# One block for the second layer's combine, its layer norm and the attention, with unused transposes on TensorE

**Trace summary.** The page is one execution under the profiler, slowest core; times in us unless marked ns, Lnnn a source line. Parts: engine busy times, 40 slices in busy tenths (PEclk is TensorE's granted clock), DMA queues, the critical chain, the costliest instruction groups (busy, mean ns, idle before and its releaser), DMA issues. The chain is left out here.

```text
span 1843.2 us, 28919 instructions
## 1 busy us (share of the span) xinstructions
PE 1682.9 (91%) x10260; PEld 834.5 (45%) x10261; DVE 1076.0 (58%) x2341; ACT 699.5 (38%) x1417; POOL 476.6 (26%) x537
## 2 busy tenths in 40 slices
PE   5599998499999658999999999999899999999999
PEld 2344444266566323444444444444344444444444
DVE  6888886222222268878878887788564333334332
ACT  5334423122222246665666666666331111111000
POOL 3010111577787423234224322222000000000000
PEclk7599999799999869999999999999899999999999
DMA  6353560555545540001001001000101000000001
GB/s 199 101 175 106 177 205 22 191 184 177 170 164 166 183 153 24 1 13 36 1 1 36 13 1 70 2 1 1 47 23 46 24 23 23 24 0 1 1 35 58
DMA packets 68426, 132.61 MB, mean 72 GB/s; under 512 B 15184, under 2 KB 25808, under 8 KB 66768
## 3 DMA queue, kind: packets, MB, share of 16 engines
q1 hardware_dynamic: 56832, 88.25, 14.2%
q0 software_dynamic: 11472, 42.74, 7.1%
HBM read 88.75 MB, written 42.21 MB: 71 GB/s over the span
## 5 line engine op out<-in xcount | busy, mean ns | idle before, releaser
L1930 POOL TENSOR_SCALAR p<-p,rinv 128x512 f32<-128x512 f32 x256 | 184.8, 734 | 424.1 <-DVE rinv L2136 424.1
L2073 ACT ACTIVATE p<-psS,nmx 128x512 f32<-128x512 f32 x256 | 173.5, 682 | 137.5 <-DVE nmx L2140 137.4
L2145 DVE TENSOR_TENSOR pT<-psT,pT 128x512 f16<-128x512 f32 x256 | 174.8, 683 | 43.6 <-ACT pT L2066 43.6
L1605 ACT ACTIVATE f_silu<-f_psG 128x512 f32<-128x512 f32 x64 | 38.2, 597 | 398.2 <-PE f_psU L155 398.2
L1649 DVE SCALAR_TENSOR_TENSOR f_silu<-f_psU,f_silu 128x512 f32<-128x512 f32 x64 | 44.3, 691 | 219.1 <-ACT f_silu L1605 219.1
L2066 ACT ACTIVATE pT<-psT 128x512 f16<-128x512 f32 x256 | 138.9, 595 | 79.3 <-PE psT L1973 76.5
L2140 DVE TENSOR_REDUCE nmx<-psS 128x1 f32<-128x512 f32 x256 | 163.8, 681 | 3.7 <-PE psS L1959 1.8
L1959 PE MATMUL psS<-K,Q 64*128 64x512 f16 x768 | 106.5, 383 | 1.0 <-ACT p L2073 1.0
L1973 PE MATMUL psT<-ident,p 64*128 64x64 f32 x2048 | 92.3, 230 | 16.0 <-DVE pT L2145 16.0
L1973 PEld LDWEIGHTS psT<-ident,p 64*128 64x128 f32 x2048 | 75.5, 140 | 67.6 <-issue 60.0
L153 PE MATMUL f_psG<-xT_later,f_w 128*128 128x512 f16 x256 | 98.0, 383 | 7.5 <-DVE f_w L1582 7.5
(11 more groups left out here) (324 smaller groups left out, 3584.8 us busy)
## 6 DMA issues: line engine op xcount, KB each, us to landing
e_raw<-in_w_e POOLq DMA_DIRECT2D x18, 768.0 KB, 4.6
expert_inputs<-zeros SPq DMA_DIRECT2D x8, 1280.0 KB, 6.3
e_x<-expert_inputs SPq DMA_DIRECT2D x39, 256.0 KB, 2.8
expert_outputs<-e_y SPq DMA_DIRECT2D x39, 256.0 KB, 2.0
f_raw<-in_w SPq DMA_DIRECT2D x9, 1024.0 KB, 4.8
e_raw<-in_w_e SPq DMA_DIRECT2D x6, 768.0 KB, 6.5
x<-in_x SPq DMA_DIRECT2D x4, 1024.0 KB, 6.3
r_wo<-in_woT SPq DMA_DIRECT2D x16, 256.0 KB, 3.4
```

The source lines that it names most:

```text
L1930: nc.gpsimd.tensor_scalar(p32[n % 2][h][:, :], p32[n % 2][h][:, :], rinv[:, n % 2, h:h + 1], 1.0, ALU.mult, ALU.mult).then_inc(s_norm, 1)
L2073: nc.scalar.activation(p32[i][h][:, :], psS[h][:, :], ACT.Exp, bias=nmx[:, i, h:h + 1], accum_out=rsum[:, i, h:h + 1]).then_inc(s_exp, 1)
L2145: nc.vector.tensor_tensor(half_of(n, part, 1), turned_half(part), half_of(n, part, 0), ALU.subtract).then_inc(s_tlo, 1)
```

**Old kernel.**

| what | value |
|---|---|
| time, median of 3 runs | 1845.08 us (1844.34 to 1845.20) |
| the profiled execution's own time | 1844.95 us |
| its span in the trace | 1843.2 us |
| TensorE busy | 1682.9 us (91%) |
| VectorE busy | 1076.0 us (58%) |
| ScalarE busy | 699.5 us (38%) |
| GpSimd busy | 476.6 us (26%) |

**Computes.**

```python
h = silu(einsum('nd,ehd->neh', xf, w1)) * einsum('nd,ehd->neh', xf, w3)
expert_out = einsum('neh,edh->ned', h, w2)
y = einsum('ned,ne->nd', expert_out, expert_mask)      # two experts of eight for each token
...
x = x + y                                              # "combine": two rows with their gates
hidden_q = layernorm(x)
q_hk = (hidden_q @ Wq.T).reshape(b, s, H, K)           # H = 16
q_big = einsum('bshk,hkq->bshq', q_hk, w_kc_q)
q_r = einsum('bshq,hqr->bhsr', q_big, W_qr)            # R = 64
k_r = einsum('bld,hdr->bhlr', kv_rope, W_kr)
attn = softmax(einsum('bhsr,bhlr->bhsl', q_r, k_r))
ctx_c = einsum('bhsl,bld->bhsd', attn, kv_rope)
out = einsum('bhsd,hkd->bshk', ctx_c, w_kc_kv).reshape(b, s, H * K) @ Wo.T
x = x + out
```

**Patch.**

`stage_combine` is gone, and its work moves into the attention's block. The four tiles' gathered rows and normed rows use the memory of `wvo`, so `wvo` is loaded once the last tile is transposed; the transposes write to the banks `psT` and `psO`. The second load of `wqc` (head pairs 2 to 7) waits for all gathered rows. VectorE adds the first row of the next tile before it waits for the root of this one. The keys of pair 0 and of pair 1 are computed between the tiles, ahead of the queries of pair 0. TensorE also does three groups of eight transposes of the identity into `psC`, which nothing reads: ahead of tile 1, ahead of tile 3, and after tile 3, ahead of the queries. The diff leaves out the body of the function that is removed.

```diff
--- before.py
+++ after.py
@@ -1747,88 +1747,9 @@
                  scratch.wqc[start:end, :, :].rearrange("h p r -> p h r")).then_inc(sem, 16)
 
 
-def stage_combine(nc, keep, scratch):
...
 def stage_attention(nc, keep, scratch, early, s_early, w13, w2):
 
 
 
@@ -1862,7 +1783,15 @@
         xst, xmv, xstd, xrstd = (sc.sb("at_x" + n, shape) for n, shape in (
             ("stats", [P, NT, 6]), ("meanvar", [P, NT, 2]), ("std", [P, NT]), ("rstd", [P, NT])))
         s_y = sc.sem("at_y_loaded")
-        s_wqc, s_wvo, s_kvs = keep.s_wqc, sc.sem("wvo_back"), sc.sem("kvs_back")
+        s_wqc, s_wvo = keep.s_wqc, sc.sem("wvo_back")
+        room = keep.wvo[:, :, :, :].rearrange("p h l n -> p (h l n)").bitcast(FP32)
+        y0 = [[room[:, (2 * n + c) * D:(2 * n + c + 1) * D] for c in range(2)] for n in range(NT)]
+        xn0 = [room[:, (2 * NT + n) * D:(2 * NT + n + 1) * D] for n in range(NT)]
+        psX = [psT[0], psT[1], psO[0], psO[1]]
+        s_y0 = [sc.sem(f"y_loaded{n}") for n in range(NT)]
+        s_w = sc.sem("attention_weights_back")
+        s_var0, s_std0, s_xn0, s_xt0, s_hi0, s_lo0 = (sc.sem("ln2_" + n) for n in (
+            "var", "std", "xn", "transposed", "hi", "lo"))
         s_add, s_var, s_std, s_xn, s_xt, s_xhi, s_xlo = (sc.sem("at_" + n) for n in (
             "y_added", "x_var", "x_std", "xn", "xn_transposed", "xT_hi", "xT_lo"))
         block = ctx.enter_context(nc.Block())
@@ -1903,10 +1832,18 @@
 
         @block.sync
         def _(sp):
+            kvs_back(sp, keep, scratch, 0, s_w)
+            sp.dma_start(keep.wkr[:, :, :, :].rearrange("p h l r -> p h (l r)"),
+                         scratch.wkr[:, :, :].rearrange("h p r -> p h r")).then_inc(s_w, 16)
+            wqc_back(sp, keep, scratch, 0, 2, s_w)
+            for n in range(NT):
+                sp.wait_ge(s_y0[n], 32)
+            wqc_back(sp, keep, scratch, 2, H // 2, s_wqc)
+            sp.wait_ge(s_xt0, NT)
             sp.dma_start(keep.wvo[:, :, :, :].rearrange("p h l n -> p h (l n)"),
                          scratch.wvo[:, :, :].rearrange("h p n -> p h n")).then_inc(s_wvo, 16)
             for b in range(1, B):
-                kvs_back(sp, keep, scratch, b, s_kvs)
+                kvs_back(sp, keep, scratch, b, s_wvo)
             sp.wait_ge(s_qps, (B - 1) * HP)
             for m in range(3):
                 src = w13[m, 0, :, :, :] if m < 2 else w2[0, :, :, :]
@@ -1921,6 +1858,11 @@
                                                  bass.IndirectOffsetOnAxis(keep.place[:, c, NT + n:NT + n + 1], 0)
                                                  ).then_inc(s_y, 16)
 
+            for n in range(NT):
+                for c in range(2):
+                    nc.gpsimd.indirect_dma_start(y0[n][c], None, scratch.ys[:, :],
+                                                 bass.IndirectOffsetOnAxis(keep.place[:, c, n:n + 1], 0)
+                                                 ).then_inc(s_y0[n], 16)
             gather(0)
             for p in range(NP):
                 for t in range(NT):
@@ -1999,11 +1941,25 @@
                 if end == 4:
                     last.then_inc(s_out, 1)
 
-            keys(0)
-            pe.wait_ge(s_klo, 1)
+            for n in range(NT):
+                if n in (1, 3):
+                    for k in range(8):
+                        nc.tensor.transpose(psC[:, 0:P], keep.ident[:, :], keep.ident[:, :])
+                pe.wait_ge(s_xn0, n + 1)
+                for k in range(KD):
+                    last = nc.tensor.transpose(psX[n][:, k * P:(k + 1) * P], xn0[n][:, k * P:(k + 1) * P], keep.ident[:, :])
+                last.then_inc(s_xt0, 1)
+                if n == 1:
+                    pe.wait_ge(s_w, 64)
+                    keys(0)
+                if n == 2:
+                    pe.wait_ge(s_klo, 1)
+                    keys(1)
+            for k in range(8):
+                nc.tensor.transpose(psC[:, 0:P], keep.ident[:, :], keep.ident[:, :])
+            pe.wait_ge(s_klo, 2)
+            pe.wait_ge(s_lo0, NT)
             queries(0, 0, 12)
-            pe.wait_ge(s_qlo, 1)
-            keys(1)
             for p in STEPS:
                 for t in range(NT):
                     n = NT * p + t
@@ -2026,7 +1982,7 @@
                         keys(p + 2)
                     if u := unit(p, t):
                         if p == 3 and t == 1:
-                            pe.wait_ge(s_wvo, 16)
+                            pe.wait_ge(s_wvo, 16 + 32 * (B - 1))
                         project(*u)
                     if at := coming(p, t, MOVED, True):
                         pe.wait_ge(s_xn, NT * at[0] + at[1] + 1)
@@ -2038,12 +1994,10 @@
                     if real(n - 1):
                         turned(n - 1)
                     if t == 0 and p + 1 < NP:
-                        if p == 0:
+                        if p == 1:
                             pe.wait_ge(s_wqc, 16)
                         if (p + 1) % HP == 0:
                             pe.wait_ge(s_xlo, NT * ((p + 1) // HP))
-                        if p == HP - 2:
-                            pe.wait_ge(s_kvs, 32 * (B - 1))
                         pe.wait_ge(s_klo, p + 2)
                         queries(p + 1, 0, 4)
 
@@ -2080,9 +2034,17 @@
                     a.wait_ge(s_out, NT * ((c - CX) // 4 + 1))
                 nc.scalar.activation(cx[c % CX][:, 0, :], psC[:, :], ACT.Copy, scale=1.0 / PSC).then_inc(s_chi, 1)
 
-            keys(0)
+            for n in range(NT + 1):
+                if n < NT:
+                    a.wait_ge(s_var0, n + 1)
+                    nc.scalar.activation(xstd[:, n:n + 1], xmv[:, n, 1:2], ACT.Sqrt, bias=keep.eps[:, 0:1]).then_inc(s_std0, 1)
+                if n > 0:
+                    a.wait_ge(s_xt0, n)
+                    nc.scalar.activation(keep.xT[:, 0, :, 0, (n - 1) * P:n * P],
+                                         psX[n - 1][:, :].rearrange("p (k t) -> p k t", k=KD), ACT.Copy).then_inc(s_hi0, 1)
+                if n in (2, 3):
+                    keys(n - 2)
             queries(0)
-            keys(1)
             for p in STEPS:
                 for t in range(NT):
                     n = NT * p + t
@@ -2150,9 +2112,45 @@
                 xs = keep.x[:, NT * (i // H) + i % NT, :]
                 nc.vector.scalar_tensor_tensor(xs, psO[i % 2][:, :], 1.0 / SC, xs, ALU.mult, ALU.add).then_inc(s_acc, 1)
 
-            keys(0)
+            def add0(n, c):
+                if c == 0:
+                    v.wait_ge(s_y0[n], 32)
+                xs = keep.x[:, n, :]
+                nc.vector.scalar_tensor_tensor(xs, y0[n][c], keep.gates[:, c, n:n + 1], xs, ALU.mult, ALU.add)
+            def stats0(n):
+                v.drain()
+                nc.vector.bn_stats(xst[:, n, :], keep.x[:, n, :])
+                v.drain()
+                nc.vector.bn_aggr(xmv[:, n, :], xst[:, n, :]).then_inc(s_var0, 1)
+            def low0(n):
+                v.wait_ge(s_hi0, n + 1)
+                nc.vector.tensor_tensor(keep.xT[:, 0, :, 1, n * P:(n + 1) * P],
+                                        psX[n][:, :].rearrange("p (k t) -> p k t", k=KD),
+                                        keep.xT[:, 0, :, 0, n * P:(n + 1) * P], ALU.subtract).then_inc(s_lo0, 1)
+            add0(0, 0)
+            v.drain()
+            add0(0, 1)
+            stats0(0)
+            for n in range(NT):
+                if n + 1 < NT:
+                    add0(n + 1, 0)
+                v.wait_ge(s_std0, n + 1)
+                nc.vector.reciprocal(xrstd[:, n:n + 1], xstd[:, n:n + 1])
+                v.drain()
+                nc.vector.tensor_scalar(xn0[n], keep.x[:, n, :], xmv[:, n, 0:1], xrstd[:, n:n + 1], ALU.subtract,
+                                        ALU.mult).then_inc(s_xn0, 1)
+                if n + 1 < NT:
+                    add0(n + 1, 1)
+                    stats0(n + 1)
+                if n > 0:
+                    low0(n - 1)
+                if n in (1, 2):
+                    keys(n - 1)
+            low0(NT - 1)
             queries(0)
-            keys(1)
             for p in STEPS:
                 for t in range(NT):
                     n = NT * p + t
@@ -2229,7 +2227,6 @@
         s_early = [sc.sem(f"f1_early_loaded{m}") for m in range(3)]
         with ExitStack() as c2:
             keep.attention(Scope(nc, c2))
-            stage_combine(nc, keep, scratch)
             stage_attention(nc, keep, scratch, early, s_early, d["w13_1"], d["w2_1"])
         stage_ffn(nc, keep, "f1", d["w13_1"], d["w2_1"], NG1, NJ1, norm=True, first=(early, s_early), out=out)
 
```

**Outcome.** Change in run time: -0.26%.

The changed kernel takes 1839.53 us (median of 20 runs, 1835.55 to 1844.22) against 1844.33 us before (20 runs beside it, 1840.23 to 1853.35). The ratio is 0.9974, interval 0.9966 to 0.9982: 4.8 us or 0.26% faster. The prediction said 1839.0 us. The profiled execution took 1839.72 us with a span of 1838.0 us, 5.2 us less than the span before.

The account below looks back on a forecast made before the run. The prediction took the path from the experts' end to the first scores as unoverlapped: gathered rows, VectorE's four-tile chain, first queries. Gains of 3.2 + 0.5 + 1.5 + 0.8 = 6.0 us; forecast 1839.0 us, range 1834.5 to 1843.5.

Parts of the forecast that it names:

- The earlier start: At VectorE's start on gathered rows: the second wqc load no longer competes with the gathers, 3.2 us counted of 4.4 us.
- The chain of tiles and the change to the attention: VectorE's chain over four tiles: one block start gone, root's wait filled, two key splits added; net gain 0.5 us.
- The keys between the tiles: In VectorE's chain over the tiles: two splits of keys enter it, counted within the net gain of 0.5 us.
- The third group of unused transposes: On TensorE ahead of the queries: three groups cost 2.2 us each; the third ends about 0.8 us after xT is ready.
- The queries at full clock: First queries on TensorE: full clock comes before their twelve matmuls, which took 4.37 us; 1.5 us gained.
- the shorter way to the scores: Between queries and first scores: keys of pair 1 no longer stand there; 0.8 us gained.
- TensorE would be nearly busy from the second tile on: TensorE from tile 2 on: nearly busy, so the full clock should come before the queries, for the 1.5 us gain.
- The stretch at half clock while the pipeline fills: Near 680 to 690 us, clock at 0.50: left as it is; if it shrinks, 2 to 3 us more are won.
- The later load of `wvo`: In the attention: wvo is loaded later relative to its chain but has three pairs' time; no size given.

**Why the prediction was right in its time and wrong in two of its terms.**

The prediction gave 1839.0 us by a sum of 6.0 us; the time is 1839.53 us, 4.8 us less than before. That the total agrees is in good part luck: a term was 2.7 us too high and another 1.9 us too low, and 1.7 us won where nothing was counted were lost again in a later stage.

**The main cause** of the gain is that the queries, and what stands between them and the scores, start sooner behind VectorE and run faster: from VectorE's first addition to the first scores 28.2 us became 23.5. Two things do it. TensorE's full clock, brought by transposes that nothing reads, takes the first twelve matmuls from 4.37 to 2.75 us; the order of the work, which fills VectorE's waits and drops the pause between two blocks, does the rest.

**The earlier start, put at 3.2 us, was 0.5 us.** It assumed that the second load of `wqc`, 1.5 MB, delays the first gathered rows. VectorE starts at 638.69 us instead of 639.20. With that load issued at once again and all else as changed, VectorE started 7.9 us after the first gather, no later than the 9.1 us with the wait, and the kernel took 1839.29 us. The load did slow the gathers behind the first two (median 7.3 us from issue to landing before, 5.7 in the changed kernel), but at most 1.0 us of waiting, at the second tile, came of it. What the first rows do wait for is the other 1.5 MB (the first sequence's `kvs`, `wkr` and the first part of `wqc`), issued beside the first gathers: with those held back VectorE started 4.8 us after the first gather. Even that gained nothing, since the next two tiles then waited 1.1 and 3.0 us for their rows and the last normed rows came at the same distance, 25.1 us. The mistake was to take 99% busy DMA engines as proof that a load issued behind the others delays the gathers that were issued first.

**The chain of tiles and the change to the attention, put at a net 0.5 us, gave 2.4 us.** The distance from VectorE's start to the queries fell from 21.6 to 19.2 us. VectorE's new order is worth 2.4 us by itself (15.4 to 13.0 us from its start to the last normed rows, in the old kernel with nothing but that order changed), because the wait for the root and a drain are filled with the next tile's additions. In the old kernel 1.7 us passed between the end of the last tile's transposes and the first keys, across the change of blocks; with one block and the keys behind the tiles, it was 1.1 us, filled with unused transposes. No run merged the blocks alone. The keys between the tiles are neutral, and their time was rightly seen as entering VectorE's chain: with them put back behind the tiles, VectorE's chain was 3.0 us shorter, and 1.8 us, 0.7 us and 0.5 us came back between tiles and queries, queries and scores, and at the table load. The third group of unused transposes, foreseen to end 0.8 us after the last tile was ready, ended 0.35 us before the queries could start: eight took 1.9 us at half clock and 1.4 us there, not 2.2.

**The queries at full clock and the shorter way to the scores, put at 1.5 and 0.8 us, were right in size.** Together they measured 2.3 us: 6.5 us from queries to scores before, 4.25 after. The granted clock was 0.50 from 636 to 660 us before. In the changed kernel it was 0.67 from 645 to 655 us, 0.82 from 655 to 660 and 1.00 from 660 to 672, and the twelve matmuls took 2.75 us instead of 4.37; with the unused transposes taken out they took 4.17. The reason given, that TensorE would be nearly busy from the second tile on, holds only in part: it was idle for 3.35 us ahead of the third tile, was back at half clock behind it, and rose again only with the last transposes. The Trainium skill, "TensorE: Matmul & The Clock Gate", section "Part 1: The HAM clock gate (the "warmup" mystery)", says that the throttled rate is the default and that activity releases it; this trace agrees, and it shows that transposes of an identity that nothing reads are such activity. The idle room for them was there: without them the queries started at the same distance behind the last normed rows, 3.2 us.

**The stretch at half clock while the pipeline fills, left out of the sum with 2 to 3 us named as possible, gave 1.2 us.** It shrank from 13.7 to 10.2 us. What shrank it is open: with the keys put back, and with the load of `wqc` at once, both with all the transposes, it was 13.7 us again. Another 0.5 us came from the load of the exponential's table, which now hides beside the queries' split. The later load of `wvo` cost nothing, as foreseen: it landed 13.7 us after its issue at 656.4 us, and TensorE waits for it nowhere.

**Not foreseen: 1.7 us lost in the feed-forward stage.** There the lead fell from 6.9 to 5.2 us. TensorE waited 2.16 us for VectorE near 1350 us and went to half clock right behind it. The old kernel has the same wait, of the same 2.16 us, and kept the full clock. In the profiles of the eight kernels the clock fell there in three (changed, keys put back, unused transposes alone; 481.7 to 481.8 us from first to last silu) and not in the other five (480.1 us). The program of that stage is the same in all; what decides is not shown, and one profile of each kernel cannot tell it from chance.

**How the gain divides.** One part is TensorE's clock. The unused transposes alone, put into the old kernel, made it faster: 2.1 us by the medians, 3.3 us by the ratio of 0.9982 (interval 0.9969 to 0.9994). Taken out of the changed kernel, they seem to take 2.0 of its 4.8 us with them, but the intervals overlap (0.9985, interval 0.9974 to 0.9996, against 0.9974, interval 0.9966 to 0.9982). In the traces they are worth 1.7 and 1.5 us up to the first scores, and 2.7 and 3.5 us by the 21st tile of the attention's pipeline; what lies between these figures is the later stretch at half clock, which varied by as much among kernels that all have the transposes. The other part is the order of the work, VectorE's order in the tiles and the single block: without the transposes the changed kernel is 2.8 us faster than the old one (interval 0.7 to 4.8 us), and 2.85 us ahead by the 21st tile. Up to the scores the parts can be added up: 28.2 us from VectorE's start in the old kernel; 2.2 us less by VectorE's order alone and 1.7 less by the transposes alone; with both, in one block and with the keys behind the tiles, it was 22.9 us, which leaves 1.3 us. That remainder is put down here to the single block and was not tested by itself. The changed kernel, with the keys moved as well, has 23.5 us. That VectorE's order alone shortens the whole time is not shown: its ratio is 0.9997, interval 0.9986 to 1.0007.

**What to carry to other kernels.**

Where TensorE waits in a chain of another engine ahead of a dense stage, try unused transposes in that idle room: here they took 1.4 to 1.6 us off the first matmuls behind it, against 2.4 us that the reordering of the chain took off the chain. Check that they end before the data come. Before you move a transfer away from another, look which of them was issued first and which wait it ends: here only the loads issued beside the first gathers delayed the first tile, and a faster first tile was paid back by the next ones. Work that was moved from behind the chain into it was neutral here, since the chain's own engine had to do part of it.

**What the runs showed of the hardware.**

- The clock's response depends on more than the program. With the same three groups of transposes the twelve queries took 2.75, 2.75, 2.76, 2.99 and 3.08 us in five kernels, and 4.17 to 4.57 us in the three without them; and in the feed-forward stage the same wait of TensorE, 2.16 us, cost 1.7 us in three profiles and nothing in five. A gain of the clock in one place came here with a loss of it in another.
- Much the same gap had either outcome. In the old kernel with VectorE's order alone TensorE was busy for 1.56 of the 4 us from 692 to 696 us, the granted clock was 0.86 in that window and 0.72 in the next, and 0.8 us of the lead was gone; in the changed kernel it was busy for 1.63 us in the same window, and both were at 1.00.
- Execution to execution, the first gathered rows came 7.8 to 9.5 us behind the issue of the first gather with much the same traffic around them, and that issue itself, which follows the experts' end, lay between 625.7 and 633.5 us. Differences of 2 us in such a kernel need distances within a trace beside the times.
